# A three-stage graph kernel: drains and barriers between the stages, clears on VectorE, an earlier slot read, row offsets in the second stage

### What does this kernel compute?

```python
h = relu(layernorm(x))
msg = relu(h[src] + edge_embedding(edge_attr))          # one row an edge
h1 = (h + segment_sum(msg, dst)) @ w1 + b1
x = x + relu(layernorm_gb(h1)) @ w2 + b2
h = relu(layernorm(x))
for W, b, g, beta in two_layers:                        # mean over the neighbours
    agg, deg = segment_sum(h[dst], src), maximum(segment_sum(1, src), 1)
    h = silu(layernorm_gb((h + agg / deg) @ W.T + b, g, beta))
return x + h
```

### Which lines change?

`Block(no_gpsimd_drain=True)` in the edge stage, the helper and all three blocks leaves out the drain of GpSimd at their end; the barrier of a phase becomes `sem_only`. The clears of the gather buffers go from GpSimd to VectorE, one semaphore step a buffer, and GpSimd's first gathers wait for their own buffer alone; the ones of the degree column are set buffer by buffer, in B only. In A the slots of `src` are read after the store of the fifth pair from the end instead of behind all stores. The phase `name_rows_of_y` is gone: its two operations stand at the end of VectorE's part of B.

```diff
     def give_back(self):
         self.nc.clear_and_free_semaphores(self.semaphores)
-        self.nc.all_engine_barrier()
+        self.nc.all_engine_barrier(sem_only=True)
...
-        name_rows_of_y(nc, MR, N, row_of["src"])
...
-        with nc.Block() as block:                        # edge stage, crowded_tiles, A, B, C
+        with nc.Block(no_gpsimd_drain=True) as block:
...
# gated_block (A)
-                in_order(K, [(0, load), (8, store)])
-                sp.wait_ge(scattered, 16 * K)
-                sp.dma_start(both[:, :, :].rearrange("p t w -> p (t w)"),
-                             slots.rearrange("(p t) w -> p (t w)", t=NT)).then_inc(slots_in, 16)
+                def read_slots(k):
+                    if k == K - 5:
+                        sp.wait_ge(scattered, 16 * K)
+                        sp.dma_start(both[:, :, :].rearrange("p t w -> p (t w)"),
+                                     slots.rearrange("(p t) w -> p (t w)", t=NT)).then_inc(slots_in, 16)
+
+                in_order(K, [(0, load), (8, store), (8, read_slots)])
...
                     if k < MR:
-                        pool.memset(mb[k][:, :, :], 0.0).then_inc(cleared, 1)
                         pool.wait_ge(cleared, k + 1)
...
             def _(dve):
+                for m in range(MR):
+                    dve.memset(mb[m][:, :, :], 0.0).then_inc(cleared, 1)
                 dve.memset(zero[:, :], 0.0).then_inc(zeroed, 1)
...
# mean_block (B, C)
             def _(pool):
-                for m in range(R):
-                    pool.memset(nb[m][:, :, :], 0.0).then_inc(cleared, 1)
-                pool.wait_ge(ones_set, R)
-
                 def gather(k):
                     wait(pool, agg_done, k - R + 1)
+                    if k < R:
+                        pool.wait_ge(cleared, k + 1)
...
                     pe.wait_ge(nb_in[k % R], 32 * (k // R + 1))
+                    if k < R and not last_layer:
+                        pe.wait_ge(ones_set, k + 1)
...
             def _(dve):
+                for m in range(R):
+                    if not last_layer:
+                        dve.memset(nb[m][:, :, D:D + 2], 1.0).then_inc(ones_set, 1)
+                    dve.memset(nb[m][:, :, 0:D], 0.0).then_inc(cleared, 1)
                 for m in range(2):
                     dve.memset(ss[m][:, :], 1.0).then_inc(ss_set, 1)
-                dve.wait_ge(cleared, R)
-                for m in range(R):
-                    dve.memset(nb[m][:, :, D:D + 2], 1.0).then_inc(ones_set, 1)
...
                 in_order(K, stages + [(2, mean), (SC, scale)])
+
+                if not last_layer:
+                    dve.tensor_scalar(later[:, :], row_of[:, :], float(first), float(N), ALU.is_ge, ALU.mult).then_inc(named, 1)
+                    dve.wait_ge(named, 1)
+                    dve.tensor_tensor(row_of[:, :], row_of[:, :], later[:, :], ALU.add)
```

More of the change, by code:

```diff
@@ L140, in program @@
         mean_block(nc, "B", N, PAIRS, TAIL, iota, ident, ones16, eps, w_sb["wt0"], bias3["bb0"],
-                   wide["g0"], wide["beta0"], lane_of["src"], row_of["src"], rdeg, h2_rows, rows[0:MR + N, :], None, y_rows, psum)
-        name_rows_of_y(nc, MR, N, row_of["src"])
+                   wide["g0"], wide["beta0"], lane_of["src"], row_of["src"], rdeg, h2_rows, rows[0:MR + N, :], None, y_rows, psum, MR)
         crowded_tiles(nc, "C", "src", EC, crowd, iota, lane_of, row_of, rows, N, banks)
@@ L807, in _ @@
                 dve.tensor_tensor(row_of[:, :], both[:, :, 1], row_shift[:, :], ALU.add)
[L810 to L821, removed]
 def crowded_tiles(nc, name, side, EC, crowd, iota, lane_of, row_of, table, shift, banks):
@@ L872, in crowded_tiles @@
         last_tile = lane_of[side].shape[1] - 1
-        with nc.Block() as block:
+        with nc.Block(no_gpsimd_drain=True) as block:
             @block.scalar
@@ L1283, in mean_block @@
 def mean_block(nc, name, N, K, TAIL, iota, ident, ones16, eps, w, bias, g_wide, b_wide, lane_of, row_of, rdeg,
-               own_rows, table, residual_rows, result, psum):
+               own_rows, table, residual_rows, result, psum, first=0):
     last_layer = residual_rows is not None
@@ L1311, in mean_block @@
         dg = ring("dg", 2, [P, 2])
+        later = sb("later", [P, row_of.shape[1]])
+        named = sem("named")
         if last_layer:
```

### What does the profiler show before the change?

The page is one execution under the profiler, slowest core; times in us unless marked ns, Lnnn a source line. Parts: engine busy times, 40 slices in busy tenths (PEclk is TensorE's granted clock), DMA queues, the critical chain, the costliest instruction groups (busy, mean ns, idle before and its releaser), DMA issues. The chain is left out here.

```text
span 2988.0 us, 58078 instructions
## 1 busy us (share of the span) xinstructions
PE 2705.6 (91%) x15107; PEld 2220.0 (74%) x15107; DVE 2463.3 (82%) x8574; ACT 2335.2 (78%) x5452; POOL 1872.7 (63%) x1764
## 2 busy tenths in 40 slices
PE   5777761999999999999998899999997899999997
PEld 2444441888888888888886788888886688888886
DVE  7999971777777777777776688888887699999998
ACT  0467671888888888888887588888888588888888
POOL 7677776655555555555552766666662788888883
PEclk8889995999999999999999899999999999999999
DMA  5234341455555555555553566666664688888886
GB/s 150 80 128 135 126 137 50 140 165 164 164 162 161 162 161 163 164 164 164 163 162 132 168 202 208 200 200 206 202 200 141 211 284 285 283 284 284 284 284 213
DMA packets 314088, 548.20 MB, mean 183 GB/s; under 512 B 78809, under 2 KB 81670, under 8 KB 313633
## 3 DMA queue, kind: packets, MB, share of 16 engines
q1 hardware_dynamic: 233654, 438.90, 44.6%
q0 software_dynamic: 76832, 103.25, 12.4%
q10 hardware_dynamic: 3274, 2.32, 0.5%
HBM read 389.65 MB, written 231.65 MB: 208 GB/s over the span
## 5 line engine op out<-in xcount | busy, mean ns | idle before, releaser
L1384 POOL DMA_INDIRECT C_nb<-rows,row_of_src x392 | 502.8, 1283 | 120.9 <-issue 106.4
L1384 POOL DMA_INDIRECT B_nb<-rows,row_of_src x392 | 394.4, 1006 | 228.2 <-PE psum L1398 159.3
L1088 POOL DMA_INDIRECT mb<-rows,row_of_dst x392 | 398.5, 1016 | 128.4 <-issue 121.3
L1095 POOL DMA_INDIRECT slots_src<-entry_src,places_src x196 | 199.7, 1019 | 386.6 <-DVE places_src L1273 376.2
L1127 PE MATMUL psum<-w_sb,ht 128*128 128x256 f32 x1568 | 394.6, 381 | 0.0
L1419 PE MATMUL psum<-wt_sb,B_ht 128*128 128x256 f32 x1568 | 392.8, 380 | 0.0
L1419 PE MATMUL psum<-wt_sb,C_ht 128*128 128x256 f32 x1568 | 392.8, 380 | 0.0
L1145 PE MATMUL psum<-w_sb,r 128*128 128x256 f32 x1568 | 371.1, 380 | 3.3 <-ACT r L1188 3.3
L1145 PEld LDWEIGHTS psum<-w_sb,r 128*128 128x128 f32 x1568 | 283.0, 190 | 34.2 <-ACT r L1188 3.8
L1127 PEld LDWEIGHTS psum<-w_sb,ht 128*128 128x128 f32 x1568 | 270.4, 193 | 43.7 <-issue 0.3
L1419 PEld LDWEIGHTS psum<-wt_sb,C_ht 128*128 128x128 f32 x1568 | 267.3, 190 | 45.4
(11 more groups left out here) (243 smaller groups left out, 7064.8 us busy)
## 6 DMA issues: line engine op xcount, KB each, us to landing
xb<-in_x_dram SPq DMA_DIRECT2D x195, 256.0 KB, 2.9
x_rows<-x1b SPq DMA_DIRECT2D x195, 256.0 KB
rows<-h2b SPq DMA_DIRECT2D x195, 256.0 KB
B_hb<-rows SPq DMA_DIRECT2D x195, 256.0 KB, 3.9
rows<-B_y SPq DMA_DIRECT2D x195, 256.0 KB, 2.5
C_hb<-rows SPq DMA_DIRECT2D x195, 256.0 KB, 4.2
C_xb<-x_rows SPq DMA_DIRECT2D x195, 256.0 KB, 3.7
out_dram<-C_res SPq DMA_DIRECT2D x195, 256.0 KB, 4.2
```

Source lines behind the costliest of these rows:

```text
L1088: pool.indirect_dma_start(out=mb[k % MR][:, j, :], out_offset=None, in_=msg_rows, in_offset=bass.IndirectOffsetOnAxis(ap=row_of[:, 2 * k + ...
L1095: pool.indirect_dma_start(out=slots, out_offset=bass.IndirectOffsetOnAxis(ap=places[:, n:n + 1], axis=0), in_=entry[:, n, :], in_offset=No ...
L1384: pool.indirect_dma_start(out=nb[k % R][:, j, 0:D], out_offset=None, in_=table, in_offset=bass.IndirectOffsetOnAxis(ap=row_of[:, 2 * k + j ...
```

### How long did it take before?

| what | value |
| --- | --- |
| time, median of 3 (lowest to highest) | 2990.65 us (2988.92 to 2993.26) |
| profiled execution: time, span | 2989.8 us, 2988.0 us |
| busy: PE, DVE, ACT, POOL | 91%, 82%, 78%, 63% |
| PE busy in 560:1560, 1680:2260 and 2400:2988 | 986.75 of 1000, 580.00 of 580, 570.49 of 588 us |
| PE busy in 1560:1680 and 2260:2400 (joins A to B, B to C) | 93.54 of 120, 108.83 of 140 us |
| idle of PE before the first-step matmuls (L1398) of B, C | 22.4 us (21.1 ended by the DMA into B_nb), 28.8 us (25.1 ended by the DMA into C_nb) |
| issue to landing of a 256 KB store (rows<-B_y) | 2.5 us |

### Faster or slower?

About level: a run takes 0.43% less time than it did.

The changed kernel took 2977.84 us (median of 5 runs, 2975.09 to 2978.44) against 2989.76 us (5 runs, 2988.92 to 2993.26) for the kernel before: ratio 0.9957, 95% interval 0.9942 to 0.9971, 11.9 us less. The profiled execution took 2978.44 us, span 2976.7 us. TensorE's busy time is the same to 0.1 us (2705.7 against 2705.6 us), so what left the span is time in which it stood idle.

A forecast was written before the change was run, and what follows sets the result against it. Long stages were taken as bound by TensorE, idle at the three joins, where savings come off almost one for one. Terms 4 + 1.9 + 2.2 + 1.7 + 2.2 + 1 = 13 us gave 2978 us, range 2972 to 2986.

The forecast's parts named there:

- The drain: First join, edge stage to gated block: most of VectorE's excess idle taken for GpSimd's drain, 4 us, with real doubt.
- the forecast's other case: First join: the 6.59 us gap of VectorE is something else than the drain; time then about 2982 us.
- Slot read and row naming: Second join: reading the slots earlier saves about 1.9 us; third join: the small row-naming phase goes, 1.7 us.
- The earlier gathers: Starts of the second and last stages: first gather 2.9 us earlier, counted as 2.2 us each because first loads compete.
- The clears on VectorE ahead of A: First join: eight clears cost 4.3 us, but VectorE waits there for its first load anyway, so called even.
- Lighter barriers and helpers without a drain: Joins between stages: together 1 us saved.
- The way to a slower end: All VectorE clears fall ahead of the first pair, early gathers only queue behind loads: about 2998 us; slower given 0.03.

### Why was the prediction right in its time, and in which terms it was not?

The forecast was 13 us less, 2978 us; the time fell 11.9 us to 2977.84 us. The main cause is the drain of GpSimd at the end of the edge stage, 5.3 of the 11.36 us that the span lost: with this drain alone put back, the changed kernel took 5.1 us more. The earlier slot read gave 2.15 us, the row naming 1.69 us and the earlier gathers at the start of the last stage 2.74 us. That the sum came so close is in part luck: single terms missed by up to 2.6 us, in both directions, and stretches that the forecast did not price (-0.77, 0.31, 0.98 and -0.54 us) cancel.

**The drain: cause right, size short (4 us forecast, 5.3 measured).** The forecast took VectorE's idle 6.59 us ahead of the first helper for GpSimd's drain, because 0.73 us is what the same gap costs at the last join and because it took GpSimd's scatters for the last work there. They were not: the last one was issued at 485.10 us and VectorE worked until 491.26 us; what ended last was the drain itself. The sequencer's own instructions, which the timeline leaves out, show it in the kernel before (how often; shortest, median and longest in ns; first and last start in us):

```profile
L313 POOLq DRAIN  x1: 9207/9207/9207, 487.4 to 487.4; - x1
```

GpSimd's drain ran 9.21 us, from 487.4 to 496.6 us, while VectorE had ended at 491.26 us. With it put back alone into the changed kernel the gap was 6.44 us and the time 2982.93 us, 5.1 us more; taken out alone of the kernel before, the gap was 1.34 us and the time 2985.99 against 2989.16 us, 3.2 us less and not clear of noise. So the forecast's other case, that the gap is something else (2982 us), did not hold. The three blocks A, B and C had drains too, 2.51 us from 1619.1, 9.39 us from 2268.9 and 10.24 us from 2940.7 us, but each had ended 20 us or more before its stage did. They were not taken out alone; with the ones of A and B in place and the slot read and row naming moved, the helpers began 3.28 us after A's last store and 3.07 us after B's last silu, against 3.21 and 3.03 us in the changed kernel without them.

**Slot read and row naming: right (1.9 and 1.7 us forecast, 2.15 and 1.69 measured).** The forecast had the slot read land after the last store and the row naming hold up the join. With these two edits alone in the kernel before, the last store of A to the helper took 3.28 instead of 5.36 us, the last silu of B (ScalarE's last step) to the helper 3.07 instead of 4.72 us, and the time was 2986.41 against 2989.16 us.

**The earlier gathers: 2.2 us forecast at each of two starts; -0.4 us in B and 2.74 us in C measured, first load to first `u` (VectorE's first use of a pair's finished product).** The step that failed is the one from an earlier first gather to a stage that is earlier by nearly as much. The gather was to start about 1 us into the stage and went out 1.54 us into it, 2.4 us sooner than before; the first matmul came only 0.53 us sooner in B and 0.84 us in C. The DMA view of the changed kernel for 1641.6 to 1643.6 us, just after the first pair's two gathers were issued (queue: packets, MB, share of 16 engines):

```profile
q1 hardware_dynamic: 355, 0.65, 86.2%
q0 software_dynamic: 83, 0.08, 11.6%
```

The six plain loads of queue q1 held the engines for 86.2% of this time, and the rows of the gathers (q0) got 11.6%. With all loads but the first held until the first pair had landed, the first matmul came 5.68 us after the first load instead of 7.61; the time, 2977.50 us, was no better: first load to first `u` was 21.77 us in B and 21.41 us in C, and the clock came back only 12.7 and 12.0 us after the first matmul. The Trainium skill, "DMA: Bandwidth & Descriptors", section "Queues, rings and completion order", says that a DMA engine goes round the queues that have work, a packet at a time: the trace agrees in that both queues move in the same 2 us, at 11.6% to 86.2%.

What B lost beyond that goes with TensorE's clock; no run held the clock, so this is argued from the traces and not shown. Windows of the changed kernel at the start of B (window, its length, busy us and instructions of PE, PE's weight loads, DVE, ACT and POOL, granted clock, DMA share, GB/s):

```profile
1637.60:1645.20 7.60, 0.00 (x0) 0.00 (x0) 3.72 (x16) 0.00 (x0) 4.81 (x5) 0.50 0.74 241
1645.20:1655.60 10.40, 7.14 (x26) 5.21 (x27) 5.68 (x20) 1.19 (x2) 7.96 (x9) 0.83 0.45 124
1655.60:1659.00 3.40, 3.40 (x12) 2.78 (x11) 0.00 (x0) 0.00 (x0) 2.48 (x4) 0.50 0.46 132
1659.00:1660.50 1.50, 1.50 (x9) 1.22 (x9) 0.03 (x1) 0.03 (x1) 1.20 (x2) 1.00 0.20 47
```

The clock rose to 2.4 GHz (1.00) inside the second window, where TensorE was busy 7.14 of 10.40 us, and fell back to 1.2 GHz (0.50) for 3.40 us of full work. The four first-step matmuls of a pair took 2.05 us at 0.50 and 1.03 us at 1.00 in these traces, so the fall cost about 1.7 us, an estimate from these figures. In the kernel with the edge stage's drain put back, the same start of B had no such fall:

```profile
1651.70:1655.40 3.70, 3.70 (x8) 2.48 (x8) 1.44 (x5) 0.00 (x0) 2.79 (x4) 0.50 0.19 50
1655.40:1658.00 2.60, 1.61 (x9) 1.18 (x8) 2.22 (x9) 0.60 (x1) 1.99 (x3) 1.00 0.51 127
1658.00:1664.60 6.60, 5.08 (x27) 4.25 (x28) 2.01 (x8) 0.60 (x2) 5.08 (x6) 1.00 0.62 178
```

There first load to first `u` was 20.64 us, with the same clears, against 22.85 us, and TensorE was busy 10.39 us in these windows against 12.04 us. Over the kernels with clears on VectorE and free loads the four starts of B and C took 20.03, 20.47, 20.64 and 22.85 us; with clears on GpSimd eight starts took 21.98 to 22.77 us. The clock alone does not part these two groups: at the start of C in the kernel before it was back 4.0 us after the first matmul, within the 3.7 to 5.4 us of the three short starts, and yet that start took 22.77 us. TensorE was busy there 10.50 of 14.60 us behind its first matmul, in the changed kernel 10.98 of 12.73 us. So of the 2.74 us in C, 0.84 us came ahead of the first matmul and the rest behind it, as shorter waits. The earlier clears are thus worth some 2 us at three of the four starts, about the forecast, and nothing at the one where the clock fell. With the clears given back to GpSimd the changed kernel took 2980.50 us, 2.7 us more, but the runs of the two overlap.

**The clears on VectorE ahead of A: called even, and even to 0.3 us.** They took 4.27 us for eight (4.3 forecast), and A's start, from its first load to VectorE's first sum of product and input, went from 31.45 to 31.14 us. With the clears given back to GpSimd in the changed kernel it took 28.90 us, but there the clock was back 3.2 us after the first matmul instead of 7.5 us, so whether the clears cost part of these 2.2 us stays open. The Trainium skill, "VectorE: DVE Perf Modes", section "Zero memsets can be issued as uint32 (trn2)", has a clear at one element a cycle whatever its type; the trace agrees that the time goes by elements, 0.53 us each for 512 words and 0.27 us for 256, but all of these have 4 bytes, so no run here tells types of other widths apart.

**Lighter barriers and helpers without a drain: 1 us forecast, nothing measured.** From a helper's first operation to the next stage's first load it is 2.43, 1.84 and 2.11 us against 2.21, 1.96 and 2.10 us. The helper starts no DMA of GpSimd here, and its drains had taken 0.03 to 0.04 us. With the full barriers kept, the single edits left 1.27, 3.28 and 3.07 us from a stage's last operation or store to the helper, against 1.19, 3.21 and 3.03 us in the changed kernel.

**The way to a slower end (2998 us, if all clears delayed the first pairs and the gathers only queued behind the loads) did not come.** The clears did fall ahead of the first pair, but beside waits that were there anyway, and the gathers behind the loads lost their lead and no more: the first matmul still came 0.53 us sooner in B and 0.84 us in C.

What stays open: A's pairs took 0.98 us less than before and the edge stage 0.77 us more; over seven kernels whose edge and pair work is the same, the pairs vary by 3 us (1101.5 to 1104.5) and the edge stage by 4 us (489.06 to 493.11), so neither is put down to the change.

### What carries over to other kernels?

Look for the engine that ends last before each join and for what its sequencer still does there: a drain of 9 us cost 5 us here where its engine was the last, and one of the same length that was over 30 us before its join left no gap to see. An earlier gather is worth what the landing of its data gains, for the first pair and the pairs behind it, so count the transfers that are issued beside it. A join's gain should be read from cuts at the same operation in both traces, since the whole time of the kernel before varied from 2984.86 to 2994.69 us, more than any term of the sum.

### What did the runs show of the hardware that I had not expected?

GpSimd's drain at the end of a block that used indirect DMAs took 9.21 us in the edge stage, 2.51 us in A, 8.63 to 9.39 us in B and 10.23 to 14.91 us in C, over the kernels that kept it, even though in the edge stage GpSimd had already waited for its scatters; what it does in that time no run shows. TensorE's clock at a stage's start came back 3.5 to 12.7 us after the first matmul in B, over seven kernels. In one execution it fell again for 3.4 us, and starts of the same code took 20.64 and 22.85 us.
